# A scan's product with C, for 4 states of 16 moved to ScalarE on transposed states

## What was changed

GpSimd keeps the product with C for n = 2, 6, 10, 14 (before 2, 5, 8, 11, 14). For n = 1, 5, 9, 13 the states are turned by TensorE into the two `Cb` banks, half a unit at a time; ScalarE copies them back into the ring with C as a scale per partition (time is now on partitions), four activations of 256 columns; and TensorE adds them to `yT` by two products with the identity. C with time on partitions (`CT`) is made once a sequence by four small matmuls and a copy. VectorE keeps n = 0, 3, 4, 7, 8, 11, 12, 15. Some small pieces of ScalarE's work move by one unit.

```diff
-POOL_C = (2, 5, 8, 11, 14)
+POOL_C = (2, 6, 10, 14)
+ACT_C = (1, 5, 9, 13)
...
+        C_USES = []
+        for q in UNIT:
+            if q not in NTH_POOL and q not in ON_ACT:
+                C_USES.append(q)
+            if q in LOGITS_AT:
+                C_USES.append(("LG", LOGITS_AT[q]))
+            if q - 1 in ON_ACT:
+                C_USES += [("T", q - 1, 0), ("T", q - 1, 1)]
...
+        def c_bank(c):
+            return Cb[C_USE[c] % 2]
...
ScalarE:
+            def times_c(q):
+                b, h, n = UNIT[q]
...
+                states = ring[:, q % RING, :].rearrange("p (e t d) -> p t e d", e=2, t=LB)
+                for j in range(2):
+                    c = ("T", q, j)
+                    act.wait_ge(C_full, C_USE[c] + 1)
+                    for i in range(2):
+                        t = 2 * j + i
+                        last = a_.activation(states[:, t, :, :], c_bank(c)[:, i * 2 * P:(i + 1) * 2 * P].rearrange("p (e d) -> p e d", e=2),
+                                             ACT.Identity, scale=CT[:, b % 2, t, n:n + 1])
+                    last.then_inc(hc_act, 1)
...
                     exp_dA(b * UPB + s)
-                    if s == 2:
+                    if b * UPB + s - 1 in ON_ACT:
+                        times_c(b * UPB + s - 1)
...
TensorE:
+            def turn(q):
+
+                pe.wait_ge(scan_done, 2 * q + 2)
+                for j in range(2):
+                    c = ("T", q, j)
+                    if C_USE[c] > 1:
+                        pe.wait_ge(*c_free(c))
+                    for i in range(2):
+                        for e in range(2):
+                            at = e * L + (2 * j + i) * P
+                            last = t_.transpose(c_bank(c)[:, (2 * i + e) * P:(2 * i + e + 1) * P], ring[:, q % RING, at:at + P], ident[:, :])
+                    last.then_inc(C_full, 1)
...
             def acc(q):
...
+                if q in ON_ACT:
+                    rows = ring[:, q % RING, :].rearrange("p (e t d) -> p t e d", e=2, t=LB)
+                    for j in range(2):
+                        pe.wait_ge(hc_act, NTH_ACT["T", q, j] + 1)
+                        last = t_.matmul(yT[:, 2 * j:2 * j + 2, :].rearrange("p t (e d) -> p t e d", e=2), ident[:, :], rows[:, 2 * j:2 * j + 2, :, :],
+                                         start=False, stop=False, skip_group_check=True)
+                    last.then_inc(acc_done, 1)
+                    return
...
                     if q in LOGITS_AT:
                         logits_of(LOGITS_AT[q])
+                    if q - 1 in ON_ACT:
+                        turn(q - 1)
                     if q >= LAG:
                         acc(q - LAG)
```

More of the change, by code:

```diff
@@ L76, in mamba_block @@
         bc_rows = sb("bc_rows", [C_HI + DS, L])
+        CT = sb("CT", [P, 2, LB, DS])
         xdbl = sb("xdbl", [XR, 2, L], f32r)
@@ L95, in mamba_block @@
         ident_ok, diag_ok = sem("ident_ok"), sem("diag_ok")
+        hc_act = sem("hc_act")
         exp_done, dbu_done, scan_done, C_full, hc_dve, hc_pool, acc_done = (sem(n) for n in
@@ L120, in mamba_block @@
         USES = ["W0", "W1", "T0.0", "T1.0", "X0.0", "X1.0", "XPT", "DTT"]
-        USES += [f"{n}.0" for n in ("XP", "DT0", "DT1", "DT2", "DT3")]
+        USES += [f"{n}.0" for n in ("XP", "DT0", "DT1", "DT2", "DT3", "CT")]
         for b in range(NB):
@@ L129, in mamba_block @@
             USES += [f"{n}.{b - 1}" for n in ("G0", "G1") if rest]
-            USES += [f"{n}.{b + 1}" for n in ("XP", "DT0", "DT1", "DT2", "DT3") if nxt]
+            USES += [f"{n}.{b + 1}" for n in ("XP", "CT", "DT0", "DT1", "DT2", "DT3") if nxt]
             USES += [f"{n}.{b - 1}" for n in ("G2", "G3") if rest]
@@ L187, in mamba_block, with c_free @@
         ON_POOL = [q for q in UNIT if UNIT[q][2] in POOL_C]
-        ON_DVE = [q for q in UNIT if UNIT[q][2] not in POOL_C]
+        ON_ACT = [q for q in UNIT if UNIT[q][2] in ACT_C]
         NTH_POOL = {q: j for j, q in enumerate(ON_POOL)}
[L192 to L195, removed]
+        LOGITS_AT = {2 * UPB + 3: 0, 3 * UPB + 3: 1, 3 * UPB + 24: 2}
+        C_USES = []
[6 more added lines that the diff above has]
+                C_USES += [("T", q - 1, 0), ("T", q - 1, 1)]
+        C_USE = {c: j for j, c in enumerate(C_USES)}
+        BY_ACT = [c for c in C_USES if isinstance(c, tuple) and c[0] == "T"]
+        BY_DVE = [c for c in C_USES if c not in BY_ACT]
+        NTH_ACT = {c: j for j, c in enumerate(BY_ACT)}
+        NTH_DVE = {c: j for j, c in enumerate(BY_DVE)}
+        def c_bank(c):
+            return Cb[C_USE[c] % 2]
+        def c_free(c):
+            last = C_USES[C_USE[c] - 2]
+            return (hc_act, NTH_ACT[last] + 1) if last in NTH_ACT else (hc_dve, NTH_DVE[last] + 1)
         block = ctx.enter_context(nc.Block())
@@ L406, in ctx_T, with columns_c @@
                     copy_use(ctxT[:, i, :], f"T{i}.{b}", lambda t: t[:, :])
+            def columns_c(b):
+                copy_use(CT[:, b % 2, :, :].rearrange("p t n -> p (t n)"), f"CT.{b}", lambda t: t[:, 0:LB * DS])
+            def times_c(q):
+                b, h, n = UNIT[q]
+                if n == ACT_C[0] and h == 0:
+                    k = USE[f"CT.{b}"]
+                    act.wait_ge(freed[k % 2], nth(k))
+                states = ring[:, q % RING, :].rearrange("p (e t d) -> p t e d", e=2, t=LB)
[7 more added lines that the diff above has]
+                    last.then_inc(hc_act, 1)
             def tap(b, eb):
@@ L530, in gate_T @@
                 if b > 0:
-                    act.wait_ge(C_full, NTH_DVE["LG", b - 1] + 1)
+                    act.wait_ge(C_full, C_USE["LG", b - 1] + 1)
                 copy_use(gT[:, i, :], f"G{i}.{b}", lambda t: t[:, :])
@@ L575, in _ @@
                     exp_dA(b * UPB + s)
-                    if s == 2:
+                    if b * UPB + s - 1 in ON_ACT:
+                        times_c(b * UPB + s - 1)
+                    if s == 0 and not rest:
+                        columns_c(0)
+                    if s == 1:
                         soft(b, 1)
@@ L581, in _ @@
                         guess_1()
-                    if s == 6 and rest:
+                    if s == 7 and rest:
                         zs_T(b, (0, 1))
@@ L615, in _ @@
                         x_dbl(b + 1)
+                    if s == 23 and nxt:
+                        columns_c(b + 1)
                     if s == 24 and nxt:
@@ L652, in times_c @@
                 dve.wait_ge(scan_done, 2 * q + 2)
-                dve.wait_ge(C_full, NTH_DVE[q] + 1)
+                dve.wait_ge(C_full, C_USE[q] + 1)
                 states = ring[:, q % RING, :].rearrange("p (e l) -> p e l", e=2)
-                v_.tensor_tensor(states, Cb[NTH_DVE[q] % 2][:, :].unsqueeze(1).to_broadcast([P, 2, L]), states, ALU.mult).then_inc(hc_dve, 1)
+                v_.tensor_tensor(states, c_bank(q)[:, :].unsqueeze(1).to_broadcast([P, 2, L]), states, ALU.mult).then_inc(hc_dve, 1)
             def conv(b, ebs):
@@ L684, in logit_copy @@
             def logit_copy(b):
-                j = NTH_DVE["LG", b]
-                dve.wait_ge(C_full, j + 1)
-                v_.tensor_copy(logits[:, b * LB:(b + 1) * LB, :].rearrange("p t e -> p (t e)"), Cb[j % 2][:, 0:LB * 8]).then_inc(hc_dve, 1)
+                dve.wait_ge(C_full, C_USE["LG", b] + 1)
+                v_.tensor_copy(logits[:, b * LB:(b + 1) * LB, :].rearrange("p t e -> p (t e)"), c_bank(("LG", b))[:, 0:LB * 8]).then_inc(hc_dve, 1)
             def stats_2(b):
@@ L784, in _ @@
                 if i == 1:
-                    dve.wait_ge(C_full, NTH_DVE["LG", b - 1] + 1)
+                    dve.wait_ge(C_full, C_USE["LG", b - 1] + 1)
                 dve.wait_ge(filled[k % 2], nth(k))
@@ L806, in fill_c, with columns_c @@
                     pe.wait_ge(freed[k % 2], nth(k))
-                if NTH_DVE[q] > 1:
-                    pe.wait_ge(hc_dve, NTH_DVE[q] - 1)
+                if C_USE[q] > 1:
+                    pe.wait_ge(*c_free(q))
                 rows = C_LO + DS
-                t_.matmul(Cb[NTH_DVE[q] % 2][:, :], pick[:, n:n + 1].to_broadcast([rows, P]), xdbl[0:rows, b % 2, :], start=True, stop=True).then_inc(C_full, 1)
+                t_.matmul(c_bank(q)[:, :], pick[:, n:n + 1].to_broadcast([rows, P]), xdbl[0:rows, b % 2, :], start=True, stop=True).then_inc(C_full, 1)
+            def columns_c(b):
+                k = USE[f"XP.{b}"]
+                pe.wait_ge(freed[k % 2], nth(k))
+                o, done = use(f"CT.{b}")
+                rows = C_LO + DS
+                for t in range(LB):
+                    last = t_.matmul(o[:, t * DS:(t + 1) * DS], xdbl[0:rows, b % 2, t * P:(t + 1) * P], pick[:, :], start=True, stop=True)
+                last.then_inc(done, 1)
+            def turn(q):
[9 more added lines that the diff above has]
+                    last.then_inc(C_full, 1)
             def acc(q):
@@ L887, in logits_of @@
                     pe.wait_ge(freed[k % 2], nth(k))
```

(9 more changed lines are left out.)

## The computation

```python
xs = (delta, Bm, Cm, u)          # along time
def step(state, xs):
    d_t, B_t, C_t, u_t = xs
    dA = jnp.exp(d_t[..., None] * A)
    state = state * dA + (d_t * u_t)[..., None] * B_t[:, None, :]
    y_t = jnp.einsum('bn,ben->be', C_t, state)   # sum over 16 states
    return (state, y_t)
y = (y + D[None, :, None] * u) * silu(z)
```

## The kernel as it stood

| | before |
|---|---|
| times of 3 runs, us | 1261.26, 1263.47, 1270.76 |
| median, us | 1263.47 |
| profiled execution, its span, us | 1263.09, 1261.3 |
| granted TensorE clock, mean | 0.858 |
| busy over the span, us: PE, DVE, ACT, POOL | 1031.8, 759.1, 529.7, 633.5 |
| scan on VectorE, 256 of 128x512 | 296.0 us, mean 1202 ns |
| last `yT` matmul of the first stage starts | 521.3 us |

### One profiled run, no edit

One profiled execution on the slowest core, in us unless ns is written; L12 is line 12 of the kernel. 1 busy time (PEld: TensorE's weight loads), 2 busy tenths in 40 slices (PEclk: granted clock), 3 DMA queues, 4 the chain that ended last, 5 costly groups with the idle time before them and its releaser, 6 DMA issues.

```text
span 1261.3 us, 19172 instructions
## 1 busy us (share of the span) xinstructions
PE 1031.8 (82%) x4840; PEld 836.5 (66%) x4840; DVE 759.1 (60%) x829; ACT 529.7 (42%) x709; POOL 633.5 (50%) x469
## 2 busy tenths in 40 slices
PE   5365767576765857548999999999999999999996
PEld 2254555455544746537888888888888888888885
DVE  4988999899989899775244243432532434315321
ACT  4756657676767564304132232321421323214210
POOL 0698999899999999214132122321321222213211
PEclk9576667668776657658999999999999999999998
DMA  7452335533452554165224243421521434315211
GB/s 198 149 157 86 111 110 132 171 90 113 121 182 79 134 154 105 44 223 191 85 98 143 85 175 116 174 104 42 183 103 39 175 110 169 113 42 183 100 36 40
DMA packets 72164, 153.44 MB, mean 122 GB/s; under 512 B 10638, under 2 KB 16782, under 8 KB 72128
## 3 DMA queue, kind: packets, MB, share of 16 engines
q1 hardware_dynamic: 55840, 116.21, 27.2%
q0 software_dynamic: 13968, 36.45, 10.6%
q10 hardware_dynamic: 2320, 0.36, 0.3%
HBM read 321.03 MB, written 18.35 MB: 269 GB/s over the span
## 4 chain that ended last, share of the span: by engine, by line
PE 53%; DVE 2%; issue 1%; DMA 1%; ACT 0%; POOL 0%; POOLq 0%; DVEq 0%; ACTq 0%
PE hp L1589 11%; PE hp L1587 11%; PE hp L1588 11%; PE yp L1589 5%; PE yp L1587 5%; PE yp L1588 5%; PE tp L1629 2%; PE xp L1581 1%; PE yp L1634 0%; DVE R L1425 0%; DMA work<-out_dram,acc_index 0%; DMA out_dram<-work,out_index 0%; DVE S_tok L1421 0%; DVE S_w L1529 0%; DVE S_w L1416 0%
## 5 line engine op out<-in xcount | busy, mean ns | idle before, releaser
L306 POOL TENSOR_TENSOR ring<-du,bB 128x1024 f32<-128x1024 f32 x128 | 309.9, 2511 | 40.8 <-DVE du L731 39.9
L649 DVE TENSOR_TENSOR_SCAN ring<-dA,ring 128x512 f32<-128x512 f32 x256 | 296.0, 1202 | 17.4 <-ACT dA L402 15.4
L830 PE MATMUL yT<-ident,ring 128*128 128x128 f32 x1024 | 184.7, 343 | 118.2 <-DVE ring L655 68.2
L830 PEld LDWEIGHTS yT<-ident,ring 128*128 128x128 f32 x1024 | 156.5, 179 | 149.7 <-DVE ring L655 85.3
L1587 PE MATMUL hp<-w_hi,xT_hi 128*128 128x512 f32 x592 | 237.8, 402 | 2.3 <-DVE xT_lo L1484 1.4
L402 ACT ACTIVATE dA<-delta,Acol 128x512 f32<-128x512 f32 x256 | 174.8, 689 | 154.4 <-DVE ring L649 152.9
L1589 PE MATMUL hp<-w_hi,xT_lo 128*128 128x512 f32 x592 | 235.7, 398 | 0.0
L1588 PE MATMUL hp<-w_lo,xT_hi 128*128 128x512 f32 x592 | 233.8, 395 | 0.0
L1228 POOL DMA_INDIRECT out_dram<-work,out_index x37 | 37.6, 1017 | 376.9 <-DVE work L1491 370.2
L1505 DVE TENSOR_TENSOR work<-hp,work 128x512 f32<-128x512 f32 x74 | 51.0, 690 | 238.5 <-PE hp L1589 238.5
L1462 DVE TENSOR_TENSOR w_lo<-stage,w_hi 128x2048 fp32r<-128x2048 f32 x48 | 108.9, 2287 | 39.0 <-ACT w_hi L1272 38.9
(11 more groups left out here) (208 smaller groups left out, 1265.8 us busy)
## 6 DMA issues: line engine op xcount, KB each, us to landing
stage<-in_L_ffn_w_kernel_dram SPq DMA_DIRECT2D x160, 1024.0 KB
stage<-in_L_ffn_wo_kernel_dram SPq DMA_DIRECT2D x78, 1024.0 KB
bB<-bcs SPq DMA_DIRECT2D x64, 512.0 KB, 3.6
bC<-bcs SPq DMA_DIRECT2D x40, 256.0 KB, 4.4
xall<-in_x_dram SPq DMA_DIRECT2D x1, 4096.0 KB, 14.2
xln_dram<-xlnb SPq DMA_DIRECT2D x4, 1024.0 KB, 6.9
out_dram<-xall SPq DMA_DIRECT2D x4, 1024.0 KB, 9.1
xall<-g POOLq DMA_DIRECT2D x7, 512.0 KB, 5.6
```

What stands on the lines that cost most here:

```text
L306: g_.tensor_tensor(ring[:, q % RING, :].rearrange("p (e l) -> p e l", e=2), dub(b, h * 2 * L, 2 * L).rearrange("p (e l) -> p e l", e=2), B ...
L649: v_.tensor_tensor_scan(o, dA[r % SB][:, :], o, 0.0, ALU.mult, ALU.add).then_inc(scan_done, 1)
L830: last = t_.matmul(yT[:, t, e * P:(e + 1) * P], ring[:, q % RING, e * L + t * P:e * L + (t + 1) * P], ident[:, :], start=False, stop=(n == ...
```

## Expected

The prediction took GpSimd for the first stage's bound, with VectorE close behind: 1263.5 - 20 (GpSimd's relief) + 2 (ScalarE's queue), so 1245 us, the second stage untouched; range 1231 to 1264 us.

## Measured

Change in run time: +1.4%.

| | before | after |
|---|---|---|
| median, us | 1264.31 (4 runs) | 1280.73 (1280.17 to 1282.88, 4 runs) |
| ratio, 95% interval | | 1.0143, 1.0123 to 1.0162 |
| span of the profiled execution, us | 1261.3 | 1278.9 |
| granted TensorE clock, mean | 0.858 | 0.889 |
| last step of VectorE on `yT`, starts at us | 521.6 | 538.2 |

The kernel became 16.4 us slower (1280.73 - 1264.31), and the first stage ends 16.6 us later, so all of it arose there; the second stage only starts later. Up to that step VectorE was busy 20.8 us less (470.6 to 449.8) and idle 37.4 us more (51.0 to 88.4).

The account below looks back on a forecast made before the run.

Parts of the forecast that it names:

- I take GpSimd for the bound and VectorE as close behind: First stage, about 40 to 525 us: GpSimd, busy 104.70 of 110 us, sets the pace; VectorE, busy 105.97, is close.
- the shorter relief: First stage: of the two full engines' savings, GpSimd's smaller 20.3 us should set the gain.
- The work removed: Products with C, first stage: GpSimd loses 8 x 2533 ns = 20.3 us, VectorE 24 x 1199 ns = 28.8 us.
- TensorE's added products: First stage, 32 units: 46 us of turning; 64 products at 0.6 to 0.8 us replace 256 transposes, about zero net.
- 25 to 30 per cent idle: First stage: ScalarE and TensorE were each said to have this much idle time, room for the added work.
- ScalarE's activations: First stage: 128 added activations of 256 columns, 0.3 to 0.5 us each, 40 to 65 us in all.
- A little goes to ScalarE's queue: First stage: a small loss in ScalarE's queue, entered as 2 us in the sum.
- The way to the other side: First stage: ScalarE's product awaits turning, holding the scan 2 us in 32 units; 64 us lost, about 1278 us; slower, chance 0.15.
- VectorE's idle time, of which the prediction set 20 us against the loss: First stage, slower case: some 20 us of idle time, with 29 us saved, offset the 64 us lost.

## Looking back

### Why the prediction was wrong

**The main cause.** VectorE sets the pace of the first stage, and ScalarE makes the exponentials for its scan just in time, in two banks. The change put ScalarE's product with C into that queue, ahead of the next exponentials and behind TensorE's turning of the states. VectorE lost 28.5 us of products and gained 37.4 us of idle time before scans (15.4 to 52.8); 31.4 us of the gain stand ahead of the scans whose exponentials come right behind ScalarE's product (3.7 to 35.1). With one side step (the softplus's correction, which can stand still behind GpSimd) taken off VectorE in all three kernels, the kernel before took 1256.4 us, the changed kernel 1273.8 us, and the changed kernel without ScalarE's product 1249.3 us: the product costs 24.5 us, and the relief of the two other engines, with TensorE's new work in, is worth only 7.1 us.

**"I take GpSimd for the bound and VectorE as close behind": this step failed first.** Both were about 95 per cent busy, and the prediction chose by that, and so took the shorter relief, GpSimd's 20.3 us, for the gain. The waits said otherwise: in the kernel before GpSimd's products with C waited 23.4 us for scans, and the scan waited 1.5 us for GpSimd. Measured: with GpSimd's 8 products fewer and VectorE's 8 more, without ScalarE's part, the kernel took 1281.1 us, as slow as the whole change, though GpSimd had 20 us less to do. So GpSimd's relief was no gain by itself; what could count was VectorE's.

**The work removed was sized rightly.** GpSimd's products fell by 22.4 us (20.3 forecast), VectorE's by 28.5 us (28.8 forecast).

**TensorE's added products were undersized, without setting the outcome by themselves.** The turning of the states took 49.7 us (46 forecast). The products with the identity took 65.9 us, 1.03 us each of 64, where 0.6 to 0.8 us were taken: the profile has two records for each float32 product of 512 columns (128 records for 64 products in the code, as 48 for the 24 of the input projection), and the prediction took the time of a record for that of a product. The transposes that fell away saved 58.6 us (184.7 to 126.1), so the products cost 7.3 us more than they replaced, not zero. "25 to 30 per cent idle" was misread for TensorE too: 70.98 us of 110 leave 35 per cent. What counted was not its room but when it came to the turning.

**ScalarE's activations were sized rightly, and their place was not priced.** They took 51.4 us (40 to 65 forecast), and ScalarE has idle time enough in total. But that idle time was mostly waiting for the scan (152.9 us before the change), with exponentials at most two ahead, and the product put into it made the scan wait. "A little goes to ScalarE's queue", the prediction's 2 us, was 24.5 us. Of this some 6 us are the activations' own time: with ScalarE's activations kept in place but waiting for nothing, the kernel took 1281.8 us, and 1275.4 us without them (the side step still on VectorE in both, taking 44 us). At the place that the change chose, the rest hangs on TensorE, which also works in order: ScalarE stood 44.9 us for its turning, and with that wait taken out the 35.1 us ahead of the scans behind the product fell to 10.7. Two places weigh most, where TensorE came late by a wait for GpSimd and a projection (scan idle 15.5 us) and by the matmuls for the gate's logits (5.7 us). With ScalarE's product moved by one unit at these two alone, the kernel took 1270.4 us, 10.3 us less. Moved by one unit everywhere it took 1284.4 us: ScalarE's wait for TensorE fell to 7.6 us, but the scan still waited 58.9 us, as the product then came together with other long pieces of ScalarE, such as the softplus's logarithm with its two table loads (three waits of 4.46 us). So a later place is no cure as such.

**The way to the other side was named.** It was that the product must wait for the turning and holds the scan, 2 us in each of 32 units, 1278 us; measured 1280.7 us. It got 0.15 of the chances. That its 1278 us came so close is partly luck, as its terms were off: 37.4 us of added waits in place of 64, very unevenly spread, and 6.7 us of these not behind the product at all; and VectorE's idle time, of which the prediction set 20 us against the loss, absorbed nothing and rose in all (51.0 to 88.4 us in the first stage).

**What stays open.** Why the relief alone is worth 7 us and not 28 is shown by place, but not in every cause. With the side step off VectorE in both, the first stage of the changed kernel without ScalarE's product is 8.4 us shorter than that of the kernel before (514.2 to 505.8 us in the profiled executions): VectorE is busy 26.5 us less up to there (455.5 to 429.1) and idle 18.1 us more (58.6 to 76.7). Of the idle time 6.7 us are for exponentials, 6.8 us for C's broadcast by TensorE, 2.1 us for the sum in `yT` and 1.6 us for a DMA. The first stand where VectorE no longer has a product to do while ScalarE makes the softplus's logarithm: three waits of 2.97 us, of 0.73 us before. They belong to the new division of the states and not to ScalarE's product. Why C's broadcasts come later was not isolated; that TensorE has more to do is a guess.

### What to carry to other kernels

When two engines are both nearly full, look at who waits for whom: here two rows (23.4 us against 1.5 us) told which of them set the pace. Idle time of an engine that feeds the pacing one just in time is no free room; work put there must be priced by where it stands in the queue and by what it waits for. When a product is moved to an engine that works in order and depends on another such engine, follow that other engine's queue to its slowest piece, because one late piece delays everything behind it. And a product taken off the pacing engine is no gain where that engine then waits for another: three waits of 0.73 us became 2.97 us each here.

### What the runs showed of the hardware

A step of VectorE with both ends in SBUF stood still while GpSimd worked back to back: the softplus's correction with two SBUF operands, 1.2 us at its shortest, took up to 13.1 us (7 in 48.8 us), and with one operand, 0.67 us at its shortest, up to 12.5 us (7 in 44.2 us). The scans and products with one operand in PSUM stayed at 1.20 to 1.21 us in every run. The Trainium skill, "SBUF — State Buffer", section "SBUF: two separate sides", says that VectorE and GpSimd share a port pair as an exclusive lock that is held for a whole instruction. The traces agree that the one is shut out by the other. How long differs: in the kernel before, the step got in after one instruction of GpSimd (2.57 us), and GpSimd's next one took 3.34 us in place of 2.37; in the three kernels whose activations waited for nothing or were taken out with this step left on VectorE, it was shut out three times across four whole instructions of GpSimd and more, until GpSimd paused. What decides between the two was not shown. A relief of VectorE can thus be lost in such a step: it took 43.6 to 48.8 us in those three kernels, against 14.8 us before the change and 18.8 us after it.
